# A selective-scan block on eight cores: GpSimd makes the scan input of states 4, 7 and 10, their decays go to PSUM, and a pair's rows of B and C come as one 8 KB stretch

## The chip, the cores and the metric

The kernel runs on the 8 cores of one Trainium2 chip; each core works on two of the 16 images, alone. The metric is the device time of the slowest core in microseconds (us). TensorE (PE), VectorE (DVE), ScalarE (ACT), GpSimd (POOL) and SyncE (SP) each run one queue of instructions in order and meet at semaphores. ACT's queue also issues DMAs.

## The reference

`x` is (16, 128, 64, 64) float32. Per image (L = 4096 tokens, 256 inner channels, 16 states, two directions):

```
h  = silu(dwconv3x3(fc1(x)))
xi, z = split(in_proj(h)); xi = silu(xi)
for each direction k (forward, backward over the tokens):
    low, B, C = split(x_proj[k] @ xi)              # 16 + 16 + 16 rows
    dt = softplus(dt_proj[k] @ low + b[k])
    for every token t:  h_n = h_n * exp(dt * A[n]) + (dt * xi) * B_n      # 256 channels x 16 states n
                        y   = sum_n h_n * C_n + D * xi
y = LayerNorm1(y0 + y1) * silu(z); y = LayerNorm2(out_proj(y)); out = fc2(y) + x
```

## The kernel before

The 256 channels are two halves of 128 partitions. A **window** is 512 tokens; a **step** is one window of one direction of one image, 32 steps in all: image 0 forward (8 windows), image 0 backward (8), and the same for image 1. In a step the 16 states n follow one another, and in every engine's program the work of a step is cut into 16 **slots**, one per state. All orders are written out by hand.

Per state and half a:

- ACT `decays` (L906): `decay = exp(dt * A[n])`, SBUF to SBUF, two instructions of 128x512, written in slot n-2 into a ring of 4 (`RING`).
- DVE `make_u` (L1178): `u_bank[a]` (PSUM) = `dtx_bank[a]` (PSUM, dt times xi) x the row of B of state n, broadcast over the partitions in `bc_rows`.
- DVE `scan` (L1182): the recurrence along 512 tokens, `h` from `decay` (SBUF) and `u_bank` (PSUM), starting from `carry` (SBUF), or from zero in a direction's first window. Half 1 goes before half 0. There is one `u_bank` per half, so `make_u` of state n follows the scans of n-1.
- POOL (L1293): `hc = h * C_n`, both halves in one instruction of 128x1024, ring of 4. It waits for both scans (`s_h`) and for PE to have read hc of four states before. The scan of state n waits for hc of state n-4, which reads the same slot of the `h` ring.
- PE `add_y` (L543): eight transposes add hc into `y_bank`, three slots later.

Around that, in fixed slots:

- The next step's dt: `low_ranks` on PE, `copy_low` on ACT (slot 1; it also stores the 32 rows of B and C to DRAM), `dt_linear` on ACT (slots 3, 4), `dt_softplus` (slot 5), `dt_sum` on POOL (slots 9, 10), `dt_times_x` on POOL (slots 11, 12, into `dtx`), `fill_dtx` on ACT (slot 15, `dtx` into `dtx_bank`, once the last `make_u` has read it).
- B and C come back from DRAM in **pairs** of states, 1024 KB each, broadcast to 128 partitions (`load_bc`, L874, on ACT's queue), into a ring of 4 pairs. ACT issues pair m in slot 2(m-2), pairs 0 and 1 of the next step in slots 12 and 14. Per partition a pair is two runs of 4 KB, B and C lying apart. DVE waits for a pair before `make_u` of its even state.
- "Early" and "late" **units** do the conv and the input projection ahead of the scan, with SiLU on ACT between two table loads. Steps 0 to 5 hold an early and a late unit, steps 6 to 21 a late one, the last ten none.
- The two **norms** follow one and two steps behind in the backward direction: `norm_stats` and `norm_moments` on DVE (norm 1 at states 4 and 5, norm 2 at state 7), `norm_var` on DVE, `inverse_root` on POOL (slots 5, 7), `norm_shift` (minus mean times root) on DVE before the scans of states 7 and 9, `normalize` on ACT (slots 8, 9). 13 steps carry both norms and 3 one; POOL's `gate` stands in slots 1 and 14.

## Time and profile before

| | |
|---|---|
| Median of 3 runs | 2024.54 us (2023.1 to 2036.81) |
| Profiled execution | 2018.08 us |
| Its span, slowest core | 2016.3 us (the others 2013.6 to 2016.0) |
| Mean granted TensorE clock | 0.811 to 0.819 of full speed |
| DVE, POOL, ACT, PE busy | 94%, 71%, 64%, 71% |
| HBM traffic | 309.01 MB read, 23.07 MB written |

The page of the profile gives for one execution the busy time of each engine and the chain of work that ended last. "Lines" group instructions by source line and operation, with the mean duration and the idle time before them. The timeline lists instructions in order of time; where one starts before its forerunner ends, "x2" merges them. The step whose first `make_u` starts at 153.40 us is step 1, that at 436.44 is step 6, that at 725.3 is step 11 (image 0, backward, both norms).

### The profile page before, as it was taken

How to read it: one execution, taken by the hardware profiler on the slowest of the kernel's cores; microseconds unless marked ns; L12 is line 12 of the kernel's file. 1: busy time of each engine (PE TensorE's matmuls, PEld its weight loads, DVE VectorE, ACT ScalarE, POOL GpSimd, SP SyncE). 2: the span in 40 equal slices, each digit the busy share in tenths (PEclk: the TensorE clock that was granted, in tenths of full speed). 3: DMA queues.
4: the chain of work that ended last, by engine and by line, in shares of the span. 5: the costliest groups of instructions: out<-in, count | busy, mean ns of one | idle time of the engine just before them, and what ended most of it. 6: DMA issues, size and time to landing. Idle time of an engine off the chain costs nothing.

```text
span 2016.3 us, 22758 instructions; the slowest of 8 cores (2013.6 to 2016.3 us)
## 1 busy us (share of the span) xinstructions
PE 1433.6 (71%) x7012; PEld 1066.7 (53%) x7012; DVE 1887.3 (94%) x2415; ACT 1282.7 (64%) x2117; POOL 1428.8 (71%) x708
## 2 busy tenths in 40 slices
PE   6788888876677768787777667666676666676555
PEld 5566666655555546565555555544444444444443
DVE  1099999999999999999999999999999999999992
ACT  1378787776666777777777666665555566665552
POOL 0077777777777778777778777777777777777762
PEclk9888989888798888898888888765566677777787
DMA  3487777886787776777777778676767676776651
GB/s 82 124 195 172 182 178 182 197 192 171 172 191 169 162 194 162 171 183 174 189 181 176 180 168 182 177 170 159 161 159 176 145 168 152 175 172 154 160 131 31
DMA packets 149214, 333.56 MB, mean 165 GB/s; under 512 B 47622, under 2 KB 65360, under 8 KB 149092
## 3 DMA queue, kind: packets, MB, share of 16 engines
q10 hardware_dynamic: 71168, 270.55, 60.1%
q1 hardware_dynamic: 77924, 61.56, 10.3%
q8 instruction: 55, 0.90, 0.2%
q14 instruction: 67, 0.55, 0.1%
HBM read 309.01 MB, written 23.07 MB: 165 GB/s over the span
## 4 chain that ended last, share of the span: by engine, by line
DVE 63%; issue 23%; PE 6%; ACT 3%; DMA 1%; DVEq 1%; POOL 1%; ACTq 0%; SPq 0%; POOLq 0%
DVE h L1184 41%; DVE u_bank L1180 19%; DVE stats L1151 2%; PE u_bank L508 2%; ACT decay L913 1%; DVEq L169 1%; DVE shift L1171 1%; POOL hc L1293 1%; PE y_bank L498 1%; PE pre_bank L530 1%; DMA decay<-in_edge_rows 1%; PE post_bank L508 0%; DVE moments L1158 0%; PE dtx_bank L521 0%; PE pre_bank L540 0%
## 5 line engine op out<-in xcount | busy, mean ns | idle before, releaser
L1293 POOL TENSOR_TENSOR hc<-h,bc_rows 128x1024 f32<-128x1024 f32 x512 | 1207.3, 2358 | 461.6 <-DVE h L1184 411.3
L1184 DVE TENSOR_TENSOR_SCAN h<-decay,carry,u_bank 128x512 f32<-128x512 f32 x896 | 1095.3, 1266 | 0.0
L498 PE MATMUL y_bank<-ident,hc 128*128 128x128 f32 x4096 | 662.8, 316 | 336.0 <-POOL hc L1293 326.4
L913 ACT ACTIVATE decay<-dt,A 128x512 f32<-128x512 f32 x1024 | 681.4, 716 | 334.1 <-DVE h L1184 324.1
L498 PEld LDWEIGHTS y_bank<-ident,hc 128*128 128x128 f32 x4096 | 552.6, 164 | 523.5 <-POOL hc L1293 426.7
L1180 DVE TENSOR_TENSOR u_bank<-dtx_bank,bc_rows 128x512 f32<-128x512 f32 x1024 | 653.5, 686 | 59.1 <-ACT dtx_bank L887 59.1
L530 PE MATMUL pre_bank<-xi,low_w 128*48 128x512 f32 x128 | 108.7, 1001 | 126.6 <-ACT xi_out L842 72.7
L508 PE MATMUL pre_bank<-x_halo,conv_w 128*128 128x256 f32 x540 | 141.6, 406 | 23.2 <-DMA x_halo<-in_x 23.2
L1184 DVE TENSOR_TENSOR_SCAN h<-decay,u_bank 128x512 f32<-128x512 f32 x128 | 149.1, 1211 | 0.5 <-ACT decay L913 0.5
L1269 POOL TENSOR_TENSOR dt<-dt_exp,dt_lin 128x512 f32<-128x512 f32 x64 | 81.3, 1271 | 92.0 <-ACT dt_exp L904 92.0
L508 PEld LDWEIGHTS pre_bank<-x_halo,conv_w 128*128 128x128 f32 x540 | 105.4, 207 | 39.1 <-DMA x_halo<-in_x 25.5
L508 PE MATMUL post_bank<-x_halo,conv_w 128*128 128x256 f32 x432 | 110.1, 404 | 6.8 <-ACT xi_out L842 6.8
L530 PEld LDWEIGHTS pre_bank<-xi,low_w 128*48 128x48 f32 x128 | 20.1, 185 | 176.0 <-ACT xi_out L842 92.6
L508 PEld LDWEIGHTS post_bank<-x_halo,conv_w 128*128 128x128 f32 x432 | 83.7, 203 | 20.8 <-issue 9.4
L887 ACT COPY dtx_bank<-dtx 128x512 f32<-128x512 f32 x64 | 37.8, 592 | 88.2 <-DVE u_bank L1180 83.0
L540 PE MATMUL pre_bank<-low_rows,dt_w 16*128 16x512 f32 x128 | 82.3, 726 | 6.3 <-ACT dt_lin L896 5.4
L1277 POOL TENSOR_TENSOR dtx<-dt,xi 128x512 f32<-128x512 f32 x64 | 81.6, 1275 | 0.0
L967 ACT ACTIVATE o<-o,shift,rstd 128x256 f32<-128x256 f32 x64 | 33.3, 592 | 65.6 <-DVE shift L1171 65.6
L895 ACT ACTIVATE dt_exp<-pre_bank,dt_b 128x512 f32<-128x512 f32 x64 | 44.1, 689 | 46.8 <-PE pre_bank L540 46.4
L593 PE MATMUL post_bank<-out_w,gated 128*128 128x256 f32 x232 | 66.5, 416 | 0.0
L521 PE MATMUL pre_bank<-hidden,in_w 128*128 128x256 f32 x216 | 65.1, 456 | 0.0
L498 PE MATMUL post_bank<-ident,o 128*128 128x128 f32 x116 | 26.2, 369 | 46.6 <-ACT o L967 46.6
...
## 6 DMA issues: line engine op xcount, KB each, us to landing
bc_rows<-bc_scratch ACTq DMA_DIRECT2D x256, 1024.0 KB, 8.3
...
```

The lines of the kernel that those rows point to most:

```text
L498: return mm(out, in_, ident[:, :], is_transpose=True, start=start, stop=True, skip_group_check=True)
L508: last = mm(out, conv_w[:, tap, a * P:(a + 1) * P], x_halo[par][:, dy:dy + ROWS, dx:dx + W], start=(tap == 0), stop=False)
L521: last = mm(out, in_w[:, c, cols], hidden[:, c, :], start=(c == 0), stop=(c == HALVES - 1))
L530: last = mm(pre_bank[0:LOW, :], low_w[:, c, :], xi[par][:, c, :], start=(c == 0), stop=(c == HALVES - 1))
L540: mm(pre_bank[:, :], dt_w[:, a * P:(a + 1) * P], low_rows[0:RANK, :], start=True, stop=True).then_inc(s_dtp, 1)
L593: mm(out, gated[:, c, j * P:(j + 1) * P], out_w[:, c, :], start=(c == 0), stop=False)
L913: last = run(decay[:, n % RING, a, :], dt[s % 2][:, a, :], ACT.Exp, scale=A[:, s // WINS % DIRS, a, n:n + 1])
L1180: V.tensor_tensor(u_bank[a][:, :], dtx_bank[a][:, :], bc_rows[:, 0, n % C_RING, :], ALU.mult).then_inc(done, 1)
L1184: V.tensor_tensor_scan(h[:, n % RING, a, way], decay[:, n % RING, a, way], u_bank[a][:, way], 0.0 if st.fresh else carry[:, n, a:a + 1], A ...
L1269: G.tensor_tensor(dt[par][:, a, :], dt_exp[:, a, :], dt_lin[:, a, :], ALU.add).then_inc(s_dt, 1)
L1277: G.tensor_tensor(dtx[:, a, :], dt[par][:, a, :], xi[par][:, a, :], ALU.mult).then_inc(s_dtx, 1)
L1293: G.tensor_tensor(hc[:, n % RING, :, :], h[:, n % RING, :, :], bc_rows[:, 1, n % C_RING, :].rearrange("p (a n) -> p a n", a=1).broadcast_t ...
```

## The change

For n in `SWAPPED` = (4, 7, 10) the two scan inputs trade places. POOL makes u for both halves in one instruction of 128x1024 and writes it into the SBUF ring slot that held the decay; it stands in POOL's slot n-3, right behind hc of state n-3. ACT writes the two decays into `u_bank` (PSUM), in slot n-1, each once the scan of the same half of state n-1 has ended. DVE has no `make_u` there and scans from both. The scratch of B and C in DRAM and `bc_rows` in SBUF are laid out state by state with B and C side by side, so that a pair is one run of 8 KB per partition; the store of the rows becomes two DMAs of 16 rows. The shift of both norms moves from DVE to POOL, as two 4-element products behind the root.

```diff
+SWAPPED = (4, 7, 10)
...
-        bc_dram = nc.dram_tensor("bc_scratch", (2, 2, STATES, WIN), F32, kind="Internal").ap()
+        bc_dram = nc.dram_tensor("bc_scratch", (2, STATES, 2, WIN), F32, kind="Internal").ap()
...
-        bc_rows = sb("bc_rows", [P, 2, C_RING, WIN])
+        bc_rows = sb("bc_rows", [P, C_RING, 2, WIN])
...
-                nc.scalar.dma_start(bc_dram[par].rearrange("c n w -> (c n) w"), low_rows[RANK:LOW, :]).then_inc(s_bcst, 16)
+                for c in range(2):
+                    rows = slice(RANK + c * STATES, RANK + (c + 1) * STATES)
+                    nc.scalar.dma_start(bc_dram[par, :, c, :], low_rows[rows, :]).then_inc(s_bcst, 16)
...
-                src = bc_dram[par:par + 1, :, 2 * m:2 * m + 2, :].broadcast_to((P, 2, 2, WIN))
-                nc.scalar.dma_start(bc_rows[:, :, at:at + 2, :], src).then_inc(s_bc[m % C_PAIRS], 16)
+                src = bc_dram[par:par + 1, 2 * m:2 * m + 2, :, :].broadcast_to((P, 2, 2, WIN))
+                nc.scalar.dma_start(bc_rows[:, at:at + 2, :, :], src).then_inc(s_bc[m % C_PAIRS], 16)
...
+            def swapped_decays(s, n):
+
+                for a, freed in ((1, s_h1), (0, s_h)):
+                    act.wait_ge(freed, s * STATES + n)
+                    run(u_bank[a][:, :], dt[s % 2][:, a, :], ACT.Exp,
+                        scale=A[:, s // WINS % DIRS, a, n:n + 1]).then_inc(s_sdecay, 1)
...
                     if n + 2 < STATES:
-                        decays(s, n + 2)
+                        if n + 2 not in SWAPPED:
+                            decays(s, n + 2)
...
                     if n % 2 == 1:
                         keep_carry(st, n)
+                    if n + 1 in SWAPPED:
+                        swapped_decays(s, n + 1)
...
             def norm_moments(i, p):
 
                 dve.wait_ge(s_stat[i], BLOCKS * (p + 1))
+                wait(dve, s_shift[i], p)
...
-            def norm_shift(i, p):
-
-                dve.wait_ge(s_rstd[i], p + 1)
-
-                wait(dve, s_norm[i], p)
-                V.scalar_tensor_tensor(out=shift[i][:, :], in0=moments[i][:, :, 0], scalar=-1.0, in1=rstd[i][:, :],
-                                       op0=ALU.mult, op1=ALU.mult).then_inc(s_shift[i], 1)
...
+                    rows = decay[:, n % RING, a, way], u_bank[a][:, way]
+                    if n in SWAPPED:
+                        rows = rows[::-1]
+                    V.tensor_tensor_scan(h[:, n % RING, a, way], rows[0], rows[1],
...
+                    if n not in SWAPPED:
+                        wait(dve, s_h1, count)
+                        make_u(n, 1, s_u1)
+                        wait(dve, s_h, count)
+                        if n == 0:
+                            dve.wait_ge(s_fill, HALVES * (s + 1))
+                        make_u(n, 0, s_u0)
...
+                    if n in SWAPPED:
+                        done = swapped_before(count)
+                        dve.wait_ge(s_su, done + 1)
+                        dve.wait_ge(s_sdecay, HALVES * done + 1)
+                    else:
+                        dve.wait_ge(s_u1, plain)
+                        dve.wait_ge(s_decay, plain)
...
                 G.tensor_tensor(rstd[i][:, :], var_eps[i][:, :], minus_half[:, :], ALU.pow).then_inc(s_rstd[i], 1)
+                wait(pool, s_norm[i], p)
+                pool.wait_ge(s_rstd[i], p + 1)
+                G.tensor_tensor(var_eps[i][:, :], moments[i][:, :, 0], minus_one[:, :], ALU.mult).then_inc(s_neg[i], 1)
+                pool.wait_ge(s_neg[i], p + 1)
+                G.tensor_tensor(shift[i][:, :], var_eps[i][:, :], rstd[i][:, :], ALU.mult).then_inc(s_shift[i], 1)
...
+            def make_u(st, n):
+
+                pool.wait_ge(s_bc[n // 2 % C_PAIRS], 16 * (2 * st.s + n // C_RING + 1))
+                G.tensor_tensor(decay[:, n % RING, :, :], dtx[:, :, :],
+                                bc_rows[:, n % C_RING, 0, :].rearrange("p (a n) -> p a n", a=1).broadcast_to((P, HALVES, WIN)),
+                                ALU.mult).then_inc(s_su, 1)
...
+                    if n + 3 in SWAPPED:
+                        make_u(st, n + 3)
                     if st.post1 and n == 5:
                         inverse_root(0, st.p1)
```

POOL in a step with both norms, from behind hc of state 1, before (hc is L1293, the gate L1262, the root L1254, dt_sum L1269):

```order
L1262 TENSOR_TENSOR gated<-gated,z_in 128x2x256
L1293 TENSOR_TENSOR hc<-h,bc_rows 128x1024 x4
L1254 TENSOR_TENSOR rstd0<-var_eps0,minus_half 128x4
L1293 TENSOR_TENSOR hc<-h,bc_rows 128x1024 x2
L1254 TENSOR_TENSOR rstd1<-var_eps1,minus_half 128x4
L1293 TENSOR_TENSOR hc<-h,bc_rows 128x1024 x2
L1269 TENSOR_TENSOR dt0<-dt_exp,dt_lin 128x512
```

and in the change (hc L1335, u L1316, the shift L1287 and L1289):

```order
L1316 TENSOR_TENSOR decay<-dtx,bc_rows 128x1024
L1297 TENSOR_TENSOR gated<-gated,z_in 128x2x256
L1335 TENSOR_TENSOR hc<-h,bc_rows 128x1024 x3
L1316 TENSOR_TENSOR decay<-dtx,bc_rows 128x1024
L1335 TENSOR_TENSOR hc<-h,bc_rows 128x1024
L1284 TENSOR_TENSOR rstd0<-var_eps0,minus_half 128x4
L1287 TENSOR_TENSOR var_eps0<-moments0,minus_one 128x4
L1289 TENSOR_TENSOR shift0<-var_eps0,rstd0 128x4
L1335 TENSOR_TENSOR hc<-h,bc_rows 128x1024 x2
L1316 TENSOR_TENSOR decay<-dtx,bc_rows 128x1024
L1284 TENSOR_TENSOR rstd1<-var_eps1,minus_half 128x4
```

The three u stand behind hc of states 1, 4 and 7, ahead of the gate and of the second root; each norm's shift stands behind its root.

ACT in slots 5 and 6 of an early step, before (decays L913, SiLU L850 between table loads, softplus L902 and L904, the load of pair 5 L881):

```order
L913 ACTIVATE decay<-dt0,A 128x512 x2
L927 COPY carry<-h 128x4
L1036 ACT_TABLE_LOAD
L850 ACTIVATE hidden<-post_bank 128x512
L1038 ACT_TABLE_LOAD
L902 ACTIVATE dt_exp<-dt_exp 128x1024
L904 ACTIVATE dt_exp<-dt_exp 128x1024
L913 ACTIVATE decay<-dt0,A 128x512 x2
L881 DMA bc_rows<-bc_scratch 128x2x1024
```

and in the change (decays L931, swapped decays L951, the load L899):

```order
L945 COPY carry<-h 128x4
L1064 ACT_TABLE_LOAD
L866 ACTIVATE hidden<-post_bank 128x512
L1066 ACT_TABLE_LOAD
L920 ACTIVATE dt_exp<-dt_exp 128x1024
L922 ACTIVATE dt_exp<-dt_exp 128x1024
L931 ACTIVATE decay<-dt0,A 128x512 x2
L951 ACTIVATE u_bank1<-dt0,A 128x512
L951 ACTIVATE u_bank0<-dt0,A 128x512
L899 DMA bc_rows<-bc_scratch 128x2048
```

The decays of state 7 have left slot 5 and stand in slot 6, behind the softplus and decays(8) and ahead of the load of pair 5.

## Rows read from the trace of the kernel before

**Rows 1.** Page: each engine's busy us, share of the span and instructions.

```profile
PE 1433.6 (71%) x7012; PEld 1066.7 (53%) x7012; DVE 1887.3 (94%) x2415; ACT 1282.7 (64%) x2117; POOL 1428.8 (71%) x708
```

**Rows 2.** Page: chain that ended last, shares by engine.

```profile
DVE 63%; issue 23%; PE 6%; ACT 3%; DMA 1%; DVEq 1%; POOL 1%; ACTq 0%; SPq 0%; POOLq 0%
```

**Rows 3.** Groups (line, engine, operation, tiles, count; busy us, mean ns; idle before, releaser).

```profile
L1293 POOL TENSOR_TENSOR hc<-h,bc_rows 128x1024 f32<-128x1024 f32 x512 | 1207.3, 2358 | 461.6 <-DVE h L1184 411.3 <-PE y_bank L498 50.3
L1277 POOL TENSOR_TENSOR dtx<-dt,xi 128x512 f32<-128x512 f32 x64 | 81.6, 1275 | 0.0
L1254 POOL TENSOR_TENSOR rstd<-var_eps,minus_half 128x4 f32<-128x4 f32 x32 | 32.4, 1013 | 18.6 <-DVE var_eps L1164 18.6
...
L1184 DVE TENSOR_TENSOR_SCAN h<-decay,carry,u_bank 128x512 f32<-128x512 f32 x896 | 1095.3, 1266 | 0.0
L1180 DVE TENSOR_TENSOR u_bank<-dtx_bank,bc_rows 128x512 f32<-128x512 f32 x1024 | 653.5, 686 | 59.1 <-ACT dtx_bank L887 59.1
...
L913 ACT ACTIVATE decay<-dt,A 128x512 f32<-128x512 f32 x1024 | 681.4, 716 | 334.1 <-DVE h L1184 324.1 <-ACT low_rows L867 5.7 <-DMA bc_rows<-bc_scratch 3.2
L887 ACT COPY dtx_bank<-dtx 128x512 f32<-128x512 f32 x64 | 37.8, 592 | 88.2 <-DVE u_bank L1180 83.0 <-POOL dtx L1277 5.1
```

**Rows 4.** Timeline, DVE (start us, us, line, operation, count): two step starts, a state between.

```profile
153.40 1.27 DVE L1180 TENSOR_TENSOR u_bank<-dtx_bank,bc_rows 128x512 f32<-128x512 f32 x2
...
436.44 1.28 DVE L1180 TENSOR_TENSOR u_bank<-dtx_bank,bc_rows 128x512 f32<-128x512 f32 x2
...
714.68 1.26 DVE L1180 TENSOR_TENSOR u_bank<-dtx_bank,bc_rows 128x512 f32<-128x512 f32 x2
715.86 2.43 DVE L1184 TENSOR_TENSOR_SCAN h<-decay,carry,u_bank 128x512 f32<-128x512 f32 x2
718.22 1.26 DVE L1180 TENSOR_TENSOR u_bank<-dtx_bank,bc_rows 128x512 f32<-128x512 f32 x2
```

**Rows 5.** Windows: us, busy us (count) of PE, PEld, DVE, ACT, POOL, PEclk, DMA, GB/s.

```profile
210.00:266.60 56.60, 46.31 (x244) 35.37 (x244) 56.60 (x65) 43.33 (x69) 42.46 (x20) 0.92 0.80 186
725.30:786.70 61.40, 45.51 (x248) 34.47 (x248) 61.35 (x88) 45.13 (x77) 46.87 (x25) 0.87 0.71 177
```

**Rows 6.** Timelines, DVE and POOL, states 7 and 9 of the step at 725.3.

```profile
754.61 0.13 DVE L1171 SCALAR_TENSOR_TENSOR shift<-moments,rstd 128x4 f32<-128x4 f32 x1
757.02 0.14 DVE L1164 TENSOR_TENSOR var_eps<-var_eps,moments 128x4 f32<-128x4 f32 x1
761.81 1.36 DVE L1171 SCALAR_TENSOR_TENSOR shift<-moments,rstd 128x4 f32<-128x4 f32 x1
...
757.18 2.35 POOL L1293 TENSOR_TENSOR hc<-h,bc_rows 128x1024 f32<-128x1024 f32 x1 [2.97 <-DVE h L1184]
760.79 2.36 POOL L1293 TENSOR_TENSOR hc<-h,bc_rows 128x1024 f32<-128x1024 f32 x1 [0.30 <-DVE h L1184]
```

**Rows 7.** Timeline, ACT and its queue (ACTq), steps at 153.4 and 436.4.

```profile
171.08 0.69 ACT L895 ACTIVATE dt_exp<-pre_bank,dt_b 128x512 f32<-128x512 f32 x1 [1.74 <-PE pre_bank L540]
...
176.88 1.06 ACT L902 ACTIVATE dt_exp<-dt_exp 128x1024 f32<-128x1024 f32 x1
...
178.94 2.55 ACT L913 ACTIVATE decay<-dt,A 128x512 f32<-128x512 f32 x4
...
454.33 0.37 ACTq L881 DMA_DIRECT2D bc_rows<-bc_scratch  x1
```

**Rows 8.** Loads of B and C: all landings, then those issued at 461.40 and 744.73.

```profile
DMA to landing us min/median/max: 6.2/8.3/14.5
...
DMA to landing us min/median/max: 8.0/8.0/8.0
...
744.73 0.37 ACTq L881 DMA_DIRECT2D bc_rows<-bc_scratch  x1
DMA to landing us min/median/max: 11.4/11.4/11.4
```

**Rows 9.** Spread of durations, ns min/median/max.

```profile
L1184 DVE TENSOR_TENSOR_SCAN h<-decay,carry,u_bank x896: 1240/1267/1298, 154.6 to 1972.3; 128x512 f32<-128x512 f32 x180
```

More of the change, by code:

```diff
@@ L158, in carries_for, with swapped_before, plain_before @@
     return carries_before(s) + (n // 2 + 1 if s % WINS < WINS - 1 else 0)
+def swapped_before(count):
+    s, n = divmod(count, STATES)
+    return s * len(SWAPPED) + sum(m < n for m in SWAPPED)
+def plain_before(count):
+    return count - swapped_before(count)
 def blocks_of(window):
@@ L214, in build @@
         minus_half = sb("minus_half", [P, BLOCKS])
+        minus_one = sb("minus_one", [P, BLOCKS])
         x_halo = [sb(f"x_halo{i}", [P, ROWS + 2, W + 2]) for i in range(2)]
@@ L291, in build @@
         s_decay = sem("decay_ready")
+        s_sdecay = sem("decay_in_psum_ready")
+        s_su = sem("u_in_sbuf_ready")
         s_u1 = sem("u1_ready")
@@ L325, in build @@
         s_rstd = [sem("norm1_rstd"), sem("norm2_rstd")]
+        s_neg = [sem("norm1_mean_negated"), sem("norm2_mean_negated")]
         s_shift = [sem("norm1_shift"), sem("norm2_shift")]
@@ L360, in build @@
         ]
-        SETUP_DVE = 6
+        SETUP_DVE = 7
         block = ctx.enter_context(nc.Block())
@@ L863, in copy_low @@
                 act.wait_ge(s_low, s1 + 1)
-                wait(act, s_bcst, 16 * s1)
+                wait(act, s_bcst, 32 * s1)
                 wait(act, s_dtp, 2 * s1)
@@ L1118, in _ @@
             V.memset(minus_half[:, :], -0.5).then_inc(s_setup_dve, 1)
+            V.memset(minus_one[:, :], -1.0).then_inc(s_setup_dve, 1)
             dve.wait_ge(s_first, 16 * len(first_constants))
@@ L1178, in make_u @@
                 def make_u(n, a, done):
-                    V.tensor_tensor(u_bank[a][:, :], dtx_bank[a][:, :], bc_rows[:, 0, n % C_RING, :], ALU.mult).then_inc(done, 1)
+                    V.tensor_tensor(u_bank[a][:, :], dtx_bank[a][:, :], bc_rows[:, n % C_RING, 0, :], ALU.mult).then_inc(done, 1)
                 def scan(n, a, done):
-                    V.tensor_tensor_scan(h[:, n % RING, a, way], decay[:, n % RING, a, way], u_bank[a][:, way],
+                    rows = decay[:, n % RING, a, way], u_bank[a][:, way]
+                    if n in SWAPPED:
+                        rows = rows[::-1]
+                    V.tensor_tensor_scan(h[:, n % RING, a, way], rows[0], rows[1],
                                          0.0 if st.fresh else carry[:, n, a:a + 1],
@@ L1193, in step @@
                         dve.wait_ge(s_bc[n // 2 % C_PAIRS], 16 * (2 * s + n // C_RING + 1))
-                    wait(dve, s_h1, count)
-                    make_u(n, 1, s_u1)
-                    wait(dve, s_h, count)
-                    if n == 0:
-                        dve.wait_ge(s_fill, HALVES * (s + 1))
-                    make_u(n, 0, s_u0)
+                    if n not in SWAPPED:
[5 more added lines that the diff above has]
+                        make_u(n, 0, s_u0)
                     if st.post2:
@@ L1210, in step @@
                             norm_moments(0, st.p1)
-                        if n == 7:
-                            norm_shift(0, st.p1)
-                    dve.wait_ge(s_u1, count + 1)
-                    dve.wait_ge(s_decay, count + 1)
+                    plain = plain_before(count + 1)
+                    if n in SWAPPED:
[5 more added lines that the diff above has]
+                        dve.wait_ge(s_decay, plain)
                     wait(dve, s_hc, count - RING + 1)
@@ L1219, in step @@
                     scan(n, 1, s_h1)
-                    dve.wait_ge(s_u0, count + 1)
+                    if n in SWAPPED:
+                        dve.wait_ge(s_sdecay, HALVES * (done + 1))
+                    else:
+                        dve.wait_ge(s_u0, plain)
                     scan(n, 0, s_h)
@@ L1237, in _ @@
             norm_var(0, end - 1)
-            norm_shift(0, end - 1)
             for p in (end - 2, end - 1):
```

9 lines of the change are left out of this document (3 added, 6 removed).

## The prediction

> **What bounds the kernel now.** I read four views. The engine shares come first: VectorE (DVE) is busy 94% of the span, GpSimd (POOL) 71%, ScalarE (ACT) 64% [rows 1]. Then the chain of waits: 63% of it is DVE and 23% "issue", the stretches between DVE's instructions in which nothing is waited for [rows 2]. Then the groups: neither the scan nor make-u has idle time before it worth naming (59.1 us is the set-up), while POOL's product hc waits 411.3 us for DVE's h and ACT's decays 324.1 us for the same [rows 3]. Last the timeline: successive u pairs start 3.54 us apart (1.18 u, 2.36 scans) with no gap [rows 4]. A step of 16 states is 56.6 us without norm work and 61.4 with both norms; DVE is busy all of it, POOL 42.5 and 46.9, ACT 43 and 45 [rows 5]. So a microsecond taken from DVE counts, as long as no other engine is late.
>
> Times below count from a step's first u. There are 32 steps: 6 with early units (image 0, first six), 10 plain, 13 with both norms, 3 with one.
>
> **What DVE loses.** States 4, 7 and 10 drop their two make-u: 1.18 us each, 3.54 a step, 113 in all [rows 4]. The 32 shift operations leave too. Those of norm 2 take 1.36 us and end with a POOL product (763.17 against 763.15); those of norm 1 take 0.13, with POOL idle until 757.18 [rows 6]. That is 16 x 1.3 = 21 us. Upper bound of the gain: 134.
>
> *Page against row.* The Trainium skill (SBUF — State Buffer, "SBUF: two separate sides") says a DVE operation with two SBUF inputs and a GpSimd operation that reads SBUF exclude each other for the whole instruction; the 1.36 us shifts agree. It speaks against the change: by it both norm_vars of a step, two SBUF inputs each, could stand behind a busier POOL, half a product each, 1.4 us a step more than I charge below, and the time would be 1956; by the 0.14 us that norm_var shows now it would be 1925.
>
> From rows alone: the two kinds of shift show that a small DVE operation can be held by a running product. norm_var 1 takes 0.14 now and starts before POOL's next product [rows 6]. In the changed step POOL is inside make_u(7) when norm_var 0 is due at 21.7. I bound the wait by 0 and one product, 2.36 [rows 3], and take 1.0, from the schedule below.
>
> **What POOL gains.** Three products of 128x1024 at 2.36 each, 2.35 apart as they overlap a little [rows 3], 7.05 us a step, and per norm two 4-element products. Their price is not in the trace. Lines through 2.36 and 1.275 us for 1024 and 512 columns [rows 3] meet zero at 0.19; the 4-element power takes 1.01 [rows 3]. I take 0.3 each, bounds 0.2 and 1.0. POOL's step becomes 42.5 + 7.05 = 49.5, or 46.9 + 7.05 + 1.2 = 55.2.
>
> POOL's schedule in a two-norm step (DVE ends state n at 3.54, 7.08, 10.6, 14.2, 16.5, 21.7, 25.3, 29.3, 32.9, 36.4, 38.8 for n = 0 to 10). If the previous hc(15) ends at 5: hc(0) 7.4, hc(1) 9.7, u(4) 12.1 (wanted 14.2), gate 13.3, hc(2) 15.7, hc(3) 18.0, hc(4) 20.4, u(7) 22.7 (wanted 26.9, behind the norm statistics of 1.6), hc(5) 25.1, root 26.7, hc(6) 29.1, hc(7) 31.7 after a wait for h. Everything queued behind make_u is late by it: hc, the root, dt_sum, dt_times_x. The scan takes back its h slot four states later, and dt_times_x ends about 54 and the fill of 2 x 0.59 behind it [rows 3] at 55.4, where the next step's u wants it at 57, so they stay covered, by 2 to 6 us; were the cover gone, DVE would wait for each microsecond that POOL is later.
>
> **The wait that it adds.** make_u(10) follows hc(7) and needs pair 5 of B and C. ACT issues that load in slot 6, now behind swapped_decays(7), which waits until state 6 is done: 25.3, or 23.6 in a plain step, where the load went out 17.9 us into the step before (454.33 against 436.44 [rows 4, 7]). Landing takes 6.2 to 14.5 us, median 8.3; a load alone at that time took 8.0 [rows 8]. Fewer loads now stand together, so I take 7.5, before any help from the 8 KB stretch. Plain: 31.2, u(10) at 33.6, wanted 33.0: 0.7 lost. Two norms: 33, 35.3, wanted 36.4; I charge 0.3 for the late ones.
>
> **What ACT does.** The decays keep their number, 716 ns each; only place and order change [rows 3]. The Exp into PSUM is not in the trace; nearest are the Exp into SBUF, 716, and the copy from SBUF into PSUM, 592 [rows 3]. With either, half 1 fits beside scan half 0 of the state before (1.18 of room), likewise half 0. But ACT is in order: at slot 3 it now stands until state 3 ends, and leaves at 14.9. In an early step dt_linear and decays(6) follow, and the second dt_linear when PE delivers, at 17.7 (171.08 - 153.40 [rows 4, 7]). From there to decays(8) ACT has 7.9 us of work, with a hidden SiLU, its two table loads and the softplus (178.94 - 171.08 [rows 7]); less decays(7), 1.25, which has gone, plus decays(8), 1.25: done at 25.6. The swapped Exp ends at 26.3 where scan(7) wants 23.6: 2.75 lost, nearly all of the 3.54. In plain steps it is 14.9 + 3 x 1.25 for dt_linear, decays(6), dt_linear, + 2.1 for the softplus (176.88 to 178.94) + 1.25 for decays(8): ACT reaches the swapped Exp at 22.0 and loses nothing. In norm steps copy_o and out_proj shift by 5 us but the statistics come before scan(7), at 26.9 against 26.6: nothing lost, with little room.
>
> **Small ones.** The second store of rows costs one more issue a step on ACT's queue, which has room; an issue there takes 0.37 us [rows 7]. The loads stay as large. One 8 KB run in place of two of 4 KB: between nothing and 1.5 us of landing; I take nothing. At the end, three root chains of 1.0 + 0.6 on POOL replace the power and a shift of 0.13 on DVE with its hop between engines: under 2 us, taken with the hops of the sum.
>
> **Sum.** Early 6 x 0.8 = 5. Plain 10 x (3.54 - 0.7) = 28. Two norms 13 x (3.54 + 1.4 - 1.0 - 0.3) = 47. One norm, 3 together, 9. Total 89; less 2 for hops. The profiled execution took 2018.08 us (span 2016.3) and would take 1931. The median of the runs is 6.5 higher, 2024.54: **1938**, rounded up to 1940, as most of the margins can only fail one way.
>
> **Rivals.**
> - *Half the gain (0.22).* Pair 5 lands after 9.5 us instead of 7.5, as many loads do that share the queue. Plain 1.0 gained, two norms 3.0, early -0.3, one norm 2 each: 10 + 39 - 2 + 6 = 53, 1971. ACT late for scan(7) in plain steps too gives the same size. For it: half of the landings are over 8.3. Against: the load stands more alone.
> - *No change (0.10).* It lands after 11.4, as pair 5 of the step at 725.3 did (issued 744.73) [rows 5, 8]: plain 35.0, u(10) 37.4, 4.4 lost, net -0.9; two norms 2.8 lost, net 1.1; early net -2.2, one norm 0. Sum -8: 2032. Against: that one left 19.4 us into its step, 5.9 earlier than the changed one can (25.3), so closer behind its forerunners; and the median of all is 8.3. This is also where the change does not do what it says: DVE freed of work only waits.
> - *Slower (0.09).* A swapped scan and a POOL operation exclude each other, since it reads PSUM first and SBUF second, with carry in SBUF. POOL then carries 3 x 2.36 more: 49.5 + 7.1 = 56.6 plain, 62.3 with norms, plus some 1.5 of waits: +1.5 x 16 and +2.4 x 16, 62 us, **2087**. It decides once swapped scans show much over 1.3 us. Against: make-u has PSUM first, SBUF second and its mean is 686 ns beside a busy POOL [rows 3]; the scan with carry, SBUF first, never passed 1298 [rows 9].
>
> The skill's rule of two SBUF inputs (same page and section) does not reach this scan, as its decays lie in PSUM; by it the time is the forecast's.
>
> **How the numbers follow.** Forecast 0.58: 1911 (all 134 but 20) to 1958. Half gain 0.22, to 2000. No change 0.10, slower 0.09, 0.01 for a larger gain. The range 1910 to 2000 leaves out about 2 in 10. A measurement tells about 1% here, 20 us: faster 0.80, same 0.11, slower 0.09.
>
> **What would show it.** Right: u pairs 2.36 apart behind states 4, 7, 10; swapped scans of 1.24 to 1.30 us; DVE still over 88% busy, POOL near 90%; plain steps of 54 us, two-norm steps of 57 to 58; idle of DVE mainly before scan(7) in the first six steps (about 2.7 each) and before scan(10) on POOL's u. norm_var 0 up to 2.4 us long. Wrong: DVE waiting for hc or dtx (POOL sets the pace), several us before scan(10) in every step (the load), scan(4) waiting for ACT, or swapped scans that end with POOL products.

## The result and the profile after

The changed kernel takes **1968.56 us**, median of 4 runs (1967.56 to 1969.61); the kernel before, in the runs beside it, 2024.42. The ratio is 0.9711, with a 95% interval of 0.9673 to 0.9749. It is faster by 56 us where 84 were forecast: inside the range, with the right sign, and at the size of the rival "half the gain". The cause is not that rival's.

The profiled execution took 1969.61 us, its slowest core 1967.8 (2018.08 and 2016.3 before). Its page, in the order engines, queue of the B and C loads, chain, groups, DMA issues:

```profile
PE 1470.5 (75%) x7012; PEld 1113.8 (57%) x7012; DVE 1764.2 (90%) x2192; ACT 1269.3 (65%) x2117; POOL 1657.6 (84%) x868
...
q10 hardware_dynamic: 38912, 270.55, 39.0%
...
DVE 25%; PE 21%; issue 20%; POOL 18%; ACT 10%; DMA 4%; ACTq 1%; SPq 1%; DVEq 0%; POOLq 0%
...
L951 ACT ACTIVATE u_bank<-dt,A 128x512 f32<-128x512 f32 x192 | 130.3, 686 | 225.8 <-DVE h L1210 225.7
L1210 DVE TENSOR_TENSOR_SCAN h<-u_bank,carry,decay 128x512 f32<-128x512 f32 x168 | 205.0, 1261 | 50.0 <-issue 44.0
L1316 POOL TENSOR_TENSOR decay<-dtx,bc_rows 128x1024 f32<-128x1024 f32 x96 | 226.7, 2362 | 22.7 <-DMA bc_rows<-bc_scratch 22.7
...
bc_rows<-bc_scratch ACTq DMA_DIRECT2D x256, 1024.0 KB, 5.2
```

DVE's busy time fell from 1887.3 [rows 1] to 1764.2 us, by 123. That is near the prediction's upper bound of 134 less what the held norm_vars cost. But DVE's share of the chain fell from 63% [rows 2] to 25%: it no longer sets the pace alone. The swapped scans are the group to look at. They have 50.0 us of idle time before them, where the scans before the change had none [rows 3]. And ACT, which writes their decays, spends 225.7 us standing for DVE's h. ACT waits for DVE, and a little later DVE waits for ACT. The view of the waits (waiter, what released it: us in all, times, longest) adds a third engine:

```profile
PE pre_bank L556 <- ACT dt_lin L914: 98.3, 25, 6.0
DVE h L1210 <- issue: 53.4, 20, 6.4
DVE h L1210 <- ACT carry L945: 13.2, 9, 2.5
DVE h L1210 <- POOL decay L1316: 3.1, 6, 1.2
```

PE stands 98.3 us for dt_lin, 25 times; L556 is dt_proj, which needs dt_linear of the half before it. Most of DVE's own waits are put down to "issue", which names no releaser; the timelines below name it.

**Where the gain went.** ACT's fill of dtx_bank opens each step, so the starts of two fills give a step's length. Two such rows of the timeline (start, us, line): 61.0 us apart, a step with both norms and a late unit.

```profile
656.03 1.19 ACT L905 COPY dtx_bank<-dtx 128x512 f32<-128x512 f32 x2 [2.76 <-DVE u_bank L1203]
...
717.00 0.59 ACT L905 COPY dtx_bank<-dtx 128x512 f32<-128x512 f32 x1
```

Summed over the steps of a kind, on the slowest core of each profiled execution:

| steps | before | after | gained | forecast |
|---|---|---|---|---|
| 0 to 5, early units | 336.3 | 345.4 | -9.1 | 5 |
| 6 to 8, 18 to 24, plain | 562.4 | 536.7 | 25.7 | 28 |
| 9, 17, 25, one norm | 178.4 | 167.2 | 11.2 | 9 |
| 10 to 16, both norms, late unit | 427.9 | 423.4 | 4.5 | 25.5 |
| 26 to 30, both norms, no unit | 306.9 | 293.7 | 13.2 | 18.2 |
| set-up, step 31 and the end | 204.4 | 201.4 | 3.0 | 1.6 |
| span | 2016.3 | 1967.8 | 48.5 | 87 |

Plain steps and those with one norm came near the forecast. The shortfall lies in three rows: 14 us in the early steps, 21 in steps 10 to 16, and 5 in 26 to 30. The other cores of the profiled execution say the same: 342.5 to 345.6 in the early steps, 412.1 to 423.4 in steps 10 to 16, 292.5 to 294.0 in steps 26 to 30.

**An early step.** Step 2, first u at 212.43. ACT, then PE, then DVE:

```profile
225.53 0.69 ACT L951 ACTIVATE u_bank<-dt,A 128x512 f32<-128x512 f32 x1 [0.35 <-DVE h L1210]
226.70 0.69 ACT L951 ACTIVATE u_bank<-dt,A 128x512 f32<-128x512 f32 x1 [0.48 <-DVE h L1210]
227.33 0.67 ACT L913 ACTIVATE dt_exp<-pre_bank,dt_b 128x512 f32<-128x512 f32 x1
231.45 0.69 ACT L913 ACTIVATE dt_exp<-pre_bank,dt_b 128x512 f32<-128x512 f32 x1 [1.66 <-PE pre_bank L556]
234.89 0.60 ACT L866 ACTIVATE hidden<-post_bank 128x512 f32<-128x512 f32 x1 [0.79 <-PE post_bank L528]
236.80 1.06 ACT L920 ACTIVATE dt_exp<-dt_exp 128x1024 f32<-128x1024 f32 x1
240.08 1.28 ACT L951 ACTIVATE u_bank<-dt,A 128x512 f32<-128x512 f32 x2
...
227.35 2.80 PE L524 MATMUL post_bank<-x_halo,conv_w 128*128 128x256 f32 x10
230.08 1.33 PE L556 MATMUL pre_bank<-low_rows,dt_w 16*128 16x512 f32 x2
...
240.84 2.46 DVE L1210 TENSOR_TENSOR_SCAN h<-u_bank,carry,decay 128x512 f32<-128x512 f32 x2 [4.75 <-issue]
```

The swapped decays of state 4 (first two rows) wait for state 3. The first half of dt_linear stands behind them in ACT's program and goes at 227.33, though it needs nothing of theirs. ACT gets its second dt_linear at 231.45, 19.0 us into the step. The SiLU, its table loads and the softplus come behind it, and the first of the swapped decays of state 7 is ready for DVE at 240.84, where scan(7) wanted it from 236.09. Each of the six early steps has such a gap: 6.42, 4.80, 4.75, 3.36, 5.11 and 5.16 us.

What holds the second dt_linear back in this step is not the first, though. ACT had read that bank by 228.6, and PE, which stands for nothing here, came to dt_proj only at 230.08, behind ten products of the conv that took 2.80 us. TensorE's granted clock over the first 24 us of this step is 0.77; in the step of the same number before the change it was 0.89. Run y4 below has the changed kernel at both clocks.

**A step with both norms and a late unit.** Step 12, first u at 780.30. ACT, PE and DVE:

```profile
793.40 0.69 ACT L951 ACTIVATE u_bank<-dt,A 128x512 f32<-128x512 f32 x1 [3.15 <-DVE h L1210]
795.68 0.69 ACT L913 ACTIVATE dt_exp<-pre_bank,dt_b 128x512 f32<-128x512 f32 x1
805.87 0.59 ACT L977 COPY o<-post_bank 128x512 f32<-128x512 f32 x1 [4.20 <-PE post_bank L610]
809.64 1.28 ACT L951 ACTIVATE u_bank<-dt,A 128x512 f32<-128x512 f32 x2
...
797.00 2.07 PE L556 MATMUL pre_bank<-low_rows,dt_w 16*128 16x512 f32 x2 [4.78 <-ACT dt_lin L914]
...
810.40 2.46 DVE L1210 TENSOR_TENSOR_SCAN h<-u_bank,carry,decay 128x512 f32<-128x512 f32 x2 [2.08 <-issue]
```

Here it is a knot: ACT stands 3.15 us, PE stands 4.78 for dt_lin, and PE's out_proj behind it makes copy_o wait 4.20. ACT gets to the swapped decays of state 7 at 809.64, and DVE loses 2.08. Steps 10 to 13 lose 1.7 to 2.1 so. In steps 14 and 15 DVE waits before scan(4) instead, 2.0 and 3.1 us, as PE's low_ranks had waited for dt_b (below, y1). Near their end steps 10 to 14 and 16 lose 0.5 to 2.0 more, put down to "ACT carry".

### The profile page after: what moved, and what is told of

Its sections match the earlier page's. It is cut to its first block, busy times and chain, and to the rows that moved or that the text cites. A ratio compares the mean times of both kernels' runs of the same rounds, so it can differ in the third digit from the quotient of the medians.

```text
span 1967.8 us, 22693 instructions; the slowest of 8 cores (1952.4 to 1967.8 us)
## 1 busy us (share of the span) xinstructions
PE 1470.5 (75%) x7012; PEld 1113.8 (57%) x7012; DVE 1764.2 (90%) x2192; ACT 1269.3 (65%) x2117; POOL 1657.6 (84%) x868
## 3 DMA queue, kind: packets, MB, share of 16 engines
q10 hardware_dynamic: 38912, 270.55, 39.0%
## 4 chain that ended last, share of the span: by engine, by line
DVE 25%; PE 21%; issue 20%; POOL 18%; ACT 10%; DMA 4%; ACTq 1%; SPq 1%; DVEq 0%; POOLq 0%
DVE h L1210 18%; POOL hc L1335 14%; DVE u_bank L1203 7%; PE y_bank L514 4%; PE post_bank L524 3%; PE pre_bank L556 2%; PE u_bank L524 2%; PE post_bank L609 2%; PE pre_bank L546 2%; DMA dt_b<-in_dt_b 2%; POOL decay L1316 2%; ACT decay L931 1%; ACT u_bank L951 1%; ACT o L992 1%; POOL dt L1304 1%
## 5 line engine op out<-in xcount | busy, mean ns | idle before, releaser
L1335 POOL TENSOR_TENSOR hc<-h,bc_rows 128x1024 f32<-128x1024 f32 x512 | 1203.8, 2361 | 155.4 <-DVE h L1210 147.2
L1210 DVE TENSOR_TENSOR_SCAN h<-decay,carry,u_bank 128x512 f32<-128x512 f32 x728 | 888.6, 1262 | 6.8 <-ACT carry L945 6.6
L514 PEld LDWEIGHTS y_bank<-ident,hc 128*128 128x128 f32 x4096 | 571.8, 165 | 359.7 <-POOL hc L1335 243.8
L931 ACT ACTIVATE decay<-dt,A 128x512 f32<-128x512 f32 x832 | 550.4, 713 | 70.3 <-DVE h L1210 67.4
L1203 DVE TENSOR_TENSOR u_bank<-dtx_bank,bc_rows 128x512 f32<-128x512 f32 x832 | 529.4, 682 | 58.9 <-ACT dtx_bank L905 57.9
L951 ACT ACTIVATE u_bank<-dt,A 128x512 f32<-128x512 f32 x192 | 130.3, 686 | 225.8 <-DVE h L1210 225.7
L1210 DVE TENSOR_TENSOR_SCAN h<-u_bank,carry,decay 128x512 f32<-128x512 f32 x168 | 205.0, 1261 | 50.0 <-issue 44.0
L1316 POOL TENSOR_TENSOR decay<-dtx,bc_rows 128x1024 f32<-128x1024 f32 x96 | 226.7, 2362 | 22.7 <-DMA bc_rows<-bc_scratch 22.7
L556 PE MATMUL pre_bank<-low_rows,dt_w 16*128 16x512 f32 x128 | 97.5, 851 | 99.0 <-ACT dt_lin L914 98.3
L1210 DVE TENSOR_TENSOR_SCAN h<-decay,u_bank 128x512 f32<-128x512 f32 x104 | 120.7, 1203 | 2.5 <-ACT carry L945 2.0
L524 PEld LDWEIGHTS pre_bank<-x_halo,conv_w 128*128 128x128 f32 x540 | 107.5, 210 | 15.4 <-DMA x_halo<-in_x 1.2
L556 PEld LDWEIGHTS pre_bank<-low_rows,dt_w 16*128 16x128 f32 x128 | 23.9, 232 | 116.0 <-ACT dt_lin L914 106.4
```

Of the source, the lines that this page charges most:

```text
L514: return mm(out, in_, ident[:, :], is_transpose=True, start=start, stop=True, skip_group_check=True)
L524: last = mm(out, conv_w[:, tap, a * P:(a + 1) * P], x_halo[par][:, dy:dy + ROWS, dx:dx + W], start=(tap == 0), stop=False)
L556: mm(pre_bank[:, :], dt_w[:, a * P:(a + 1) * P], low_rows[0:RANK, :], start=True, stop=True).then_inc(s_dtp, 1)
L931: last = run(decay[:, n % RING, a, :], dt[s % 2][:, a, :], ACT.Exp, scale=A[:, s // WINS % DIRS, a, n:n + 1])
L951: run(u_bank[a][:, :], dt[s % 2][:, a, :], ACT.Exp, scale=A[:, s // WINS % DIRS, a, n:n + 1]).then_inc(s_sdecay, 1)
L1203: V.tensor_tensor(u_bank[a][:, :], dtx_bank[a][:, :], bc_rows[:, n % C_RING, 0, :], ALU.mult).then_inc(done, 1)
```

## The experiments

All were timed in turn with the kernel before on the same chip; a ratio is to that. The diffs are against the changed kernel unless said. Three groups of kernels shared a chip each: x1 to x4 (before: 2021.15), x5 to x7 (2022.52), y1 to y4 (2026.16).

### x1: the 8 KB stretch alone

The kernel before, with the change's layout of `bc_scratch` and `bc_rows` and the two stores of 16 rows, nothing else:

```diff
-        bc_rows = sb("bc_rows", [P, 2, C_RING, WIN])
+        bc_rows = sb("bc_rows", [P, C_RING, 2, WIN])
```

> The kernel before with only the 8 KB layout of B and C (scratch, SBUF tile, two stores of 16 rows, the loads). Theory A (VectorE sets the pace there and never waits for a load, so a faster load is worth nothing): landing of the loads drops from 8.3 to about 5.2 us as in the changed kernel, time 2018 to 2030, ratio 0.998 to 1.003. Rival B (less traffic in flight also helps others, TensorE's inputs or the neighbours' HBM): more than 1% faster, below 2004.

Measured 2019.92, ratio 1.0004 (0.9981 to 1.0027). The queue carries 38912 packets and is busy 39.9%. The loads on its page:

```profile
bc_rows<-bc_scratch ACTq DMA_DIRECT2D x256, 1024.0 KB, 5.3
```

The loads land 3 us sooner and the time does not move: in the kernel before, DVE waits for none of them.

### x2: the shift alone

```diff
-SWAPPED = (4, 7, 10)
+SWAPPED = ()
```

with the old layout of B and C: of the change only the shift on GpSimd is left.

> The kernel before with only the shift of both norms moved to GpSimd (no swapped state, 4 KB layout). Theory A (a shift on VectorE stands behind a running GpSimd product, norm_var mostly does not, as GpSimd is idle then): 16 x 1.3 = 21 us less, 2000 to 2008. Rival B (norm_var or the normalize behind GpSimd takes the place): less than 10 us, 2015 to 2025.

Measured 2001.74, ratio 0.9882 (0.9851 to 0.9914): 24 us by the ratio with the interval from 17 to 30, 19 by the medians. The 21 of the prediction stand. norm_var's mean is 154 ns here, as POOL makes no u; with the swap it is longer (below).

### x3: the change without the 8 KB stretch

```diff
-        bc_rows = sb("bc_rows", [P, C_RING, 2, WIN])
+        bc_rows = sb("bc_rows", [P, 2, C_RING, WIN])
```

with the scratch and the store as before.

> The changed kernel with the old layout of B and C (two runs of 4 KB per partition, one store). Theory A (GpSimd's u of state 10 waits for pair 5, as the prediction says; with landings of 8.3 us instead of 5.2 it shows): VectorE waits 0.5 to 2 us before scan(10) in most steps and GpSimd's wait for loads rises from 23 us to 60 to 100; time 10 to 30 us over the changed kernel, 1980 to 2000. Rival B (what is late is ScalarE at scan(7), the load is covered): within 5 us of the changed kernel, 1965 to 1974.

Measured 1981.82 (1971.1 to 1993.6), ratio 0.9768 (0.9716 to 0.9819), against 0.9711 with the stretch. Its waits, and the loads on its page:

```profile
DVE h L1208 <- POOL decay L1314: 26.6, 12, 5.4
```

```profile
bc_rows<-bc_scratch ACTq DMA_DIRECT2D x256, 1024.0 KB, 8.3
```

DVE now waits for POOL's u 26.6 us in 12 places, up to 5.4 at a time; with the stretch it is 3.1 in 6. The ten plain steps take 556.2 us in place of 536.7. So the stretch is worth some 10 us, and only in the changed kernel. The medians differ by 13 and the two intervals overlap: the waits are the firmer evidence. Not all of it need be make_u(10): PE also waits 83.5 us for dt_b here, where it is 40.3 with the stretch.

### x4: dt_linear ahead of the swapped decays

In ACT's slot 3, the swapped decays of state 4 go behind copy_o and the first half of dt_linear. The same instructions, another order:

```diff
-                    if n + 1 in SWAPPED:
+                    if n + 1 in SWAPPED and n != 3:
                         swapped_decays(s, n + 1)
...
                         if n == 3:
                             dt_linear(s + 1, 0)
+                    if n == 3:
+                        swapped_decays(s, n + 1)
+                    if not st.last:
```

> The changed kernel with one move on ScalarE: in slot 3 the swapped decays of state 4 come after copy_o and dt_linear(0), not before. Theory A (the decays of state 4 hold ScalarE until state 3 has ended; dt_linear(0) behind them makes TensorE's second dt_proj and its conv late, and with them the SiLU, the softplus and the decays of state 7): the idle time of VectorE before scan(7) falls from about 4.9 to at most 3 us in the first six steps and from 2.1 to under 0.5 in the norm steps; 20 to 35 us less, 1933 to 1949. Rival B (TensorE is late by its own work, at a lower granted clock): waits before scan(7) stay over 4 and 1.5 us, time within 8 us of 1968.

Measured 1940.44, ratio 0.9581 (0.9549 to 0.9614): 28 us under the changed kernel's median, and where the forecast had put it. The gaps before scan(7) fall to 1.8 and five times 1.5 in the early steps and vanish in the norm steps. PE's wait for dt_lin is 5.7 us in place of 98.3. What was forecast for norm steps is still not there: 3.1 to 5.9 us are now lost before scan(4) in steps 12 to 17, where PE waits for dt_b (below, y1). And the order is not all that differs: steps 1 to 5 ran here at a granted clock of 0.86 to 0.93 on all cores, where most of them had 0.73 to 0.77 in the first profile. Measured again beside the changed kernel (y1, y4), the same order gives 20 us.

### x7: only two states swapped

```diff
-SWAPPED = (4, 7, 10)
+SWAPPED = (7, 10)
```

> The changed kernel with states 7 and 10 swapped only, state 4 as before. Theory A (the swap of state 4 gives back by its hold on ScalarE what it saves on VectorE): 32 x 1.18 = 38 us more of VectorE work, but the waits before scan(7), about 50 us in all, shrink to under 10: time 1945 to 1965, not slower than the changed kernel. Rival B (each swapped state brings its full 1.18 us and the waits before scan(7) have another cause): 30 to 38 us slower, 1998 to 2007.

Measured 1957.11, ratio 0.9665 (0.9610 to 0.9719), with the medians 11 us under the change's. State 4's swap takes two make-u a step from DVE, 38 us in all, and yet the kernel without it is no slower: the swap costs about what it saves. PE's wait for dt_lin here is 5.6. The intervals overlap by 0.0046 and the two were not timed side by side, so which of them is faster is not shown. One part of the forecast missed: the waits before scan(7) did not shrink to under 10. On the slowest core they are 2.1 to 4.5 us in each of steps 1 to 5, 18 in all, though nothing swapped stands ahead of dt_linear; its granted clock there is 0.73 to 0.84. On cores 4 to 7, at 0.86 and more, the early steps take 326.0 to 327.1 in place of 340.4.

### x6: the swapped decays of state 7 earlier too

x4, with those of state 7 ahead of decays(8) in slot 6:

```diff
+                    if n == 6:
+                        swapped_decays(s, 7)
                     if n + 2 < STATES:
```

> x4 with the swapped decays of state 7 ahead of decays(8) in slot 6. Theory A (where ScalarE comes late to slot 6, in the first six steps, decays(8) is 1.25 us of its delay): the 1.5 us before scan(7) in those steps fall to about 0.3, the norm steps change little: 5 to 9 us less than x4, 1931 to 1935. Rival B (decays(8), now held until state 6 has ended, comes late for scan(8)): new waits before scan(8) or (9), time equal or higher.

Measured 1950.83, ratio 0.9639 (0.9584 to 0.9695): no gain over x4, by the medians 10 us worse. A miss in time; x4's kernel itself measured 1940.44 and, as y1, 1948.31, so the 10 are not shown to be the edit's. On the slowest core the early gaps before scan(7) were still 1.7 us, and the idle time of DVE under "issue" rose from 36.8 to 45.4 us; its granted clock in steps 1 to 5 was 0.73 to 0.81. On cores 4 and 5, at 0.87 to 0.93, those gaps are gone but for 0.6 in step 0, and the early steps take 321.3 us, where x4 had 325.9 to 327.6: there the edit does what was expected of it.

### x5 and y1, y2: the window's load ahead of the output store

In x4 the norm steps lose time before scan(4). The edit was run as x5, and again as y2 with x4's kernel (y1) beside it on one chip. The edit, on SyncE against x4:

```diff
                     load_window(s + 1, ...)
+                if held:
+                    store_out(*held.pop())
...
                 if st.post2:
-                    store_out(st.p2, st.p2 // WINS, WINS - 1 - st.p2 % WINS)
+                    held.append((st.p2, st.p2 // WINS, WINS - 1 - st.p2 % WINS))
```

> x4 with one move on SyncE: a step's store of the output is issued after the load of the next window (xi, low_w, dt_w, dt_b), not before. Theory A (in the norm steps of x4 the load of the window stands behind the output store, which waits for the result of slot 12; TensorE's low_ranks then waits for dt_b, and copy_low, dt_linear(0) and the decays of state 4 behind it): VectorE's idle before scan(4), 3.1 to 5.9 us in seven norm steps of x4, falls under 1 us, TensorE's wait for dt_b from 51 us to under 15; 15 to 27 us less than x4, 1913 to 1926. Rival B (low_ranks is late by the xi projection on ScalarE in slot 0 of the same step): waits before scan(4) stay over 2 us, time within 6 us of x4's 1940.

x5 measured 1941.50, ratio 0.9582 (0.9538 to 0.9626), no better than x4, though PE's wait for dt_b was down to 9.2 us. Its profile shows where the gain went: steps 10 to 16 take 408.1 us in place of x4's 424.5, but the early steps, which the edit does not touch, 341.4 in place of 327.3, at a granted clock of 0.74 to 0.77 in steps 1 to 5, and cores 4 and 5 started their first u at 108.5 us instead of about 97.

> x4 once more, beside the changed kernel on one chip. Theory A (order on ScalarE): 22 to 34 us under the changed kernel measured here, the same as between the two earlier runs. Rival C (the gain of x4 came from a chip on which its TensorE clock was granted higher, 0.83 against 0.79): under 12 us below it.

> x5 once more, beside x4 on one chip. Theory A (the window's load stood behind the output store; x5 was measured on a chip with a lower TensorE clock, which hid its gain): 8 to 20 us under x4, as TensorE's waits for dt_b and VectorE's waits before scan(4) in the norm steps go. Rival B (another wait takes its place, the decays of states 14 and 15 behind copy_ot and the SiLU): within 5 us of x4.

y1 measured 1948.31, ratio 0.9618 (0.9582 to 0.9655), 19.5 us under the changed kernel of the same group (y4): short of the 22 to 34 expected, above the 12 of its rival. y2 measured 1930.70, ratio 0.9543 (0.9498 to 0.9587). y1, from the end of step 11 into step 12, SyncE's queue, PE and DVE:

```profile
755.16 0.37 SPq L454 DMA_DIRECT2D out<-result  x1
755.70 0.57 SPq L429 DMA_DIRECT2D xi<-xi_scratch  x1
...
757.47 1.04 SPq L432 DMA_DIRECT2D dt_b<-in_dt_b  x1
...
768.26 3.62 PE L546 MATMUL pre_bank<-xi,low_w 128*48 128x512 f32 x4 [6.33 <-DMA dt_b<-in_dt_b]
...
780.18 2.46 DVE L1213 TENSOR_TENSOR_SCAN h<-u_bank,carry,decay 128x512 f32<-128x512 f32 x2 [3.47 <-issue]
```

SyncE holds the next window's xi and weights back until the result of the step is ready to be stored, so low_ranks on PE starts at 768.26 after 6.33 us of idle time. dt_linear follows, and now the swapped decays stand behind it: 3.47 us before scan(4). The waits of y1, then those of y2:

```profile
PE pre_bank L546 <- DMA dt_b<-in_dt_b: 73.5, 14, 9.3
DVE h L1213 <- issue: 44.8, 21, 5.3
```

```profile
PE pre_bank L551 <- DMA dt_b<-in_dt_b: 8.4, 1, 8.4
DVE h L1218 <- issue: 18.2, 16, 2.9
DVE h L1218 <- ACT carry L950: 7.8, 7, 2.0
```

73.5 us become 8.4, and steps 10 to 16 take 410.1 in place of 427.7: 17.6 us, the same as the two medians differ by. Over all cores these steps take 406.9 to 412.3 in y2 and 405.3 to 411.3 in x5, against 408.9 to 427.7 in y1 and 405.0 to 425.3 in x4: on a few cores the load was not late without the edit either.

### y3: the second norm's chain first

y2, with the root of norm 2 ahead of make_u(10) on POOL, and its normalize ahead of the swapped decays of state 10 on ACT:

```diff
+                    if st.post2 and n == 7:
+                        inverse_root(1, st.p2)
                     if n + 3 in SWAPPED:
                         make_u(st, n + 3)
...
+                    if st.post2 and n == 9:
+                        normalize(1, o, st.p2)
                     if n + 1 in SWAPPED and n != 3:
                         swapped_decays(s, n + 1)
```

> x5 with the second norm's root ahead of the u of state 10 on GpSimd, and its normalize ahead of the swapped decays of state 10 on ScalarE. Theory A (the u of state 10 and the swapped decays stand in the chain root, normalize, transposes, SiLU, decays(15), which VectorE waits for 0.5 to 2 us at the end of late norm steps): those waits go, nothing new before scan(10): 4 to 12 us under x5. Rival B (the u of state 10, now 1.6 us later, comes late for scan(10), or the swapped decays do): waits of 0.5 to 2 us before scan(10) in 13 steps, time equal to x5 or up to 15 us above.

Measured **1920.44**, ratio 0.9495 (0.9451 to 0.9540), the fastest of all and 47 us under the changed kernel beside it (y4). DVE is busy 92%. All of its scan waits over 1 us in sum:

```profile
DVE h L1218 <- issue: 17.6, 11, 2.9
DVE h L1218 <- POOL decay L1324: 5.8, 5, 2.7
```

The wait on "ACT carry" is gone, and with it the gaps late in the norm steps. The gain over y2 is 10 us by the medians; the intervals overlap, but steps 10 to 16 show it by themselves: 399.1 to 400.1 on the eight cores against 406.9 to 412.3.

### y4: the changed kernel again

> The changed kernel once more, on the chip of the three above. Theory A and the record: 0.971 of the kernel before, 1960 to 1972. Rival C (the chip matters as much as the order of work): below 1955.

Measured 1967.77, ratio 0.9715 (0.9674 to 0.9756), as expected. The granted TensorE clock of its cores is 0.811 to 0.830, where the first profile of the same kernel had 0.774 to 0.794. The time is the same, and so is the wait for dt_lin:

```profile
PE pre_bank L556 <- ACT dt_lin L914: 110.7, 28, 6.1
DVE h L1210 <- issue: 49.3, 20, 5.8
```

But the mean over the whole run hides the early steps. On the slowest core, number 6, step 1 is granted 0.93 and step 2 0.72. The windows (as in rows 5), then step 1 and step 2, each PE's conv, ACT's second dt_linear and scan(7):

```profile
157.00:181.20 24.20, 21.69 (x111) 15.54 (x112) 23.44 (x26) 18.58 (x29) 21.68 (x10) 0.93 0.43 151
212.50:236.70 24.20, 22.36 (x88) 15.28 (x89) 23.72 (x27) 15.52 (x26) 21.05 (x9) 0.72 0.45 152
...
169.93 2.33 PE L524 MATMUL post_bank<-x_halo,conv_w 128*128 128x256 f32 x10
174.14 0.69 ACT L913 ACTIVATE dt_exp<-pre_bank,dt_b 128x512 f32<-128x512 f32 x1
182.96 2.46 DVE L1210 TENSOR_TENSOR_SCAN h<-u_bank,carry,decay 128x512 f32<-128x512 f32 x2 [2.52 <-issue]
...
228.07 2.80 PE L524 MATMUL post_bank<-x_halo,conv_w 128*128 128x256 f32 x10
232.17 0.69 ACT L913 ACTIVATE dt_exp<-pre_bank,dt_b 128x512 f32<-128x512 f32 x1 [2.35 <-PE pre_bank L556]
241.56 2.46 DVE L1210 TENSOR_TENSOR_SCAN h<-u_bank,carry,decay 128x512 f32<-128x512 f32 x2 [5.34 <-issue]
```

The same kernel, the same order, the same core: the second dt_linear comes 17.2 us into step 1 and 19.7 into step 2, DVE stands 2.52 and 5.34 us before scan(7), and the steps take 55.6 and 58.6. Steps 0 to 5 together, in us, by the clock that a core was granted in the first 24 us or so of steps 1 to 5:

| | at 0.86 and more | most of them at 0.73 to 0.78 |
|---|---|---|
| changed kernel | 334.7 to 335.3 (six cores of y4) | 342.5 to 345.6 (the first profile) |
| dt_linear first | 325.9 to 327.6 (x4, and six cores of y1) | 340.8 to 342.2 (six cores of x5) |
| kernel before | 336.2 to 336.3 (the clock 0.84 to 0.93) | none |

At an equal clock the order gives 8 us here, over 4 of them in step 0 (56.1 us become 51.7); the lower clock costs 8 to 10 us in the changed kernel and 15 with dt_linear first. Within y4 the cores granted 0.828 and more ended at 1940.2 to 1945.7, the slowest, at 0.811, at 1966.1. So the clock has a share in the 28 us that are missing from the forecast 84, and in the 28 that x4 seemed to give. In the kernel before it had none: there a norm step takes 61.4 us at 0.66 as at 0.93. What makes the clock fall on one core and not on another is not shown.

**The four by kind of step**, in us of the slowest core, from the fills as above:

| steps | before | after | y1 | y2 | y3 |
|---|---|---|---|---|---|
| 0 to 5 | 336.3 | 345.4 | 327.3 | 332.8 | 333.7 |
| 6 to 8, 18 to 24 | 562.4 | 536.7 | 532.1 | 532.9 | 532.1 |
| 9, 17, 25 | 178.4 | 167.2 | 168.6 | 164.6 | 164.1 |
| 10 to 16 | 427.9 | 423.4 | 427.7 | 410.1 | 400.1 |
| 26 to 30 | 306.9 | 293.7 | 288.9 | 288.3 | 285.9 |

Between these two profiles dt_linear first gives 18 us in the early steps, 8 by the order and the rest by the clock. It gives none in 10 to 16, as the late window takes over there, and 5 to 8 in 26 to 30. The window gives 18 in 10 to 16, the norm chain 10. In y3 a step with both norms takes 57.2 us at a granted clock anywhere from 0.73 to 1.00, and a plain one 53.1. That is what DVE's own work takes. What is left is mostly in the early steps, 1.5 to 4.6 us each before scan(4) and scan(7) together, the most where the clock is 0.77.

## Why the prediction was right, and where it was wrong

**What DVE loses: right.** Make-u left as counted, 113 us. The shift is worth what was charged: 21 forecast, 24 (17 to 30) in x2.

**The held norm_var: right in kind, charged too high.** norm_var 0 of step 12, beside POOL's make_u(7):

```profile
801.92 0.79 DVE L1194 TENSOR_TENSOR var_eps<-var_eps,moments 128x4 f32<-128x4 f32 x1
...
800.34 2.35 POOL L1316 TENSOR_TENSOR decay<-dtx,bc_rows 128x1024 f32<-128x1024 f32 x1
```

They end at 802.71 and 802.69. That is the rule of the Trainium skill (SBUF — State Buffer, "SBUF: two separate sides") that the prediction cites, and the trace agrees. Over all 32 the mean is 380 ns:

```profile
L1194 DVE TENSOR_TENSOR var_eps<-var_eps,moments 128x4 f32<-128x4 f32 x32 | 12.1, 380 | 0.3
L1289 POOL TENSOR_TENSOR shift<-var_eps,rstd 128x4 f32<-128x4 f32 x32 | 6.5, 203 | 2.5
```

12.1 us against 4.5 at the 0.14 of [rows 6]: 8 us in all, where 1.0 in each of 13 steps made 13. 21 of the 32 were not held at all (130 to 160 ns); ten took about 790, the longest 1277.

**What POOL gains: right.** 2.36 us a product, 0.20 for each 4-element product (0.3 charged, bounds 0.2 and 1.0). POOL is busy 84%, not "near 90%", and waits for DVE's h more than DVE for it.

**The load of pair 5: the term was mis-sized.** The landing was taken as 7.5 and the 8 KB stretch as worth "between nothing and 1.5 us; I take nothing". x1 measured 8.3 to 5.3, 3 us. With it DVE waits 3.1 us for POOL's u in all, where 0.7 a plain step and 0.3 a norm step made 11. Without it (x3) the waits are 26.6. With it, four of the ten plain steps wait for u at all, 0.5 to 1.2 us each.

**What ACT does: the step that failed.** The mechanism was seen: "ACT is in order: at slot 3 it now stands until state 3 ends". Three things beside it were not.

*Norm steps.* The prediction moved copy_o and out_proj by 5 us and found "nothing lost, with little room". It left out PE's waits on the way: PE stands for dt_lin, out_proj behind it comes later still, and ACT behind that. This costs about 2 us before scan(7) in steps 10 to 13 and 0.9 to 2.1 in each of 26 to 30. The second normalize, late behind it, costs up to 2.0 near the end, and in steps 14 and 15 the late window 2.0 and 3.1. These steps hold 26 of the 39 us between the forecast of 87 and the 48.5 of the profile. TensorE's clock has a part here too: in y4, steps 12 to 15 of cores 2 and 3, granted 0.86, take 57.8 to 58.2 us with no wait before scan(7), where those at 0.73 to 0.80 take about 61. How the 2 us divide between the order and the clock is not shown.

*Step 0.* It was charged as the other early steps, 2.75. Its first dt_linear could go at 6.8 us (x4) and now goes at 12.95, and DVE loses 6.4.

*TensorE's clock in steps 1 to 5.* The prediction took "the second dt_linear when PE delivers, at 17.7", read from a step granted 0.86, and so 2.75 us lost. At that clock this came true: in y4 the steps granted 0.86 to 0.93 have the second dt_linear at 17.2 to 17.9 and lose 2.5 to 3.0, and gain 0.4 to 1.0 each over the kernel before, where 0.8 was forecast. At 0.72 to 0.78 it comes at 18.8 to 19.7, by TensorE's own work, and 4.5 to 5.3 are lost. That was the first profile in most steps: 14 us of shortfall in the early steps, some 10 of them by the clock. The prediction carried no term for it, though it has DVE wait for what PE delivers.

The order of work was worth 20 us on one chip (y4 to y1) and 28 between the first profile's group and x4's. y2 and y3 gave the rest by removing other lateness: the window behind the output store and the norm chain behind make_u(10) are also waits that DVE's 61 us steps had covered, and 57 us steps do not.

**The rivals.** "Half the gain" gave the size, 1971, but for pair 5 landing after 9.5 us; it landed sooner, and the plain steps lost 2.3 us more than forecast in all. Its second clause, ACT late for scan(7), was the right place in the wrong steps. "No change" needed a landing of 11.4. "Slower" falls with one line, the spread of the swapped scans (ns min/median/max):

```profile
L1210 DVE TENSOR_TENSOR_SCAN h<-decay,carry,u_bank x728: 1241/1260/1281, 155.6 to 1920.7; 128x512 f32<-128x512 f32 x182
L1210 DVE TENSOR_TENSOR_SCAN h<-u_bank,carry,decay x168: 1245/1258/1285, 168.6 to 1903.0; 128x512 f32<-128x512 f32 x168
```

Neither order of inputs is held by POOL.

**What would show it.** Plain steps of 54 us: 53.7. Two-norm steps of 57 to 58: 60.5 in steps 10 to 16, 58.7 in 26 to 30. Idle before scan(7) in the first six steps, about 2.7 each: the place was right, the size 4.9 on average; 2.5 to 3.0 in steps 1 to 5 where the clock was as before. DVE over 88% busy: 90. Of the signs of being wrong, scan(4) did wait, in steps 14, 15 and 18.
